# Value matmuls in two 64-row tiles, one transpose of the probabilities, and a PSUM bank shared by two stages

## The diff under test

The product of probabilities and values becomes two products of 64 rows each, one for each graph, in two banks of `ps_y`; `p_t` loses its zero halves, and one transpose over 128 partitions fills it. The copies out of `ps_y` read the two banks in the order of the graphs. To make room, layer 2's input transposes write to the projection's bank (`ps_zt`), with waits for the residual add before them. The copies of the input for the fourth pair of a group, and the copy of its values, no longer stand in the slot before.

```diff
@@ -108,7 +108,7 @@
         v_s = [sb(f"v_s{b}", [P, E]) for b in range(2)]
         t_s = sb("t_s", [P, H * NODES])
         e_s = [sb(f"e_s{b}", [P, H * NODES]) for b in range(2)]
-        p_t = sb("p_t", [P, H, 2, NODES])
+        p_t = sb("p_t", [P, H, NODES])
         y_h = sb("y_h", [P, E], FP32R)
         y_l = sb("y_l", [P, E], FP32R)
         x_res = [sb(f"x_res{b}", [P, E]) for b in range(2)]
@@ -127,9 +127,8 @@
         ps_s = pb("ps_s", [P, H * NODES])
         ps_qk = [pb(f"ps_qk{b}", [P, TOK]) for b in range(2)]
         ps_v = pb("ps_v", [P, E])
-        ps_t = pb("ps_t", [P, KT * P])
-        ps_y = pb("ps_y", [P, E])
-        ps_z = pb("ps_z", [P, E])
+        ps_zt = pb("ps_zt", [P, E])
+        ps_y = pb("ps_y", [P, 2, E])
 
         ident_in = sem("ident_in")
         const_in = sem("const_in")
@@ -236,6 +235,14 @@
                 if between is not None and layer + 1 < LAYERS:
                     between(layer + 1)
 
+        def y_of(ps):
+
+            return ps[:, :, 0:E // 2].rearrange("p b (g n) -> p b g n", g=KT)
+
+        def by_graph(y):
+
+            return y[:].rearrange("p (g b n) -> p b g n", g=KT, b=2)
+
         def v_ahead(s, plus):
@@ -352,7 +359,7 @@
 
             def transpose_x(b):
                 for t in range(KT):
-                    last = nc.tensor.transpose(ps_t[:, t * P:(t + 1) * P], x_in[b][:, t * P:(t + 1) * P], idn[:])
+                    last = nc.tensor.transpose(ps_zt[:, t * P:(t + 1) * P], x_in[b][:, t * P:(t + 1) * P], idn[:])
                 last.then_inc(t_done, 1)
 
             def qk_tile(t, par, count):
@@ -439,6 +446,7 @@
                     pe.wait_ge(ident_in, LOADED)
                     pe.wait_ge(x_loaded[s.k % 4], s.ring(AHEAD, 4))
                     pe.wait_ge(xt_kept, s.count(AHEAD))
+                    pe.wait_ge(z_ready, s.count(0) + Z_CREDIT)
                     transpose_x(s.k % 4)
@@ -448,13 +456,16 @@
                 pe.wait_ge(v_kept, s.count(1) + V_CREDIT)
                 pe.wait_ge(pt_ready, s.count(1))
                 pe.wait_ge(yl_kept, s.count(0) + YL_CREDIT)
+                pe.sem_inc(passed, 1)
                 for g in range(KT):
-                    for hh in range(HG):
-                        h = HG * g + hh
-                        last = nc.tensor.matmul(ps_y[DH * hh:DH * hh + DH, g * P:(g + 1) * P],
-                                                v_s[s.k % 2][:, DH * h:DH * h + DH],
-                                                p_t[:, h, :, :].rearrange("p b n -> p (b n)"),
-                                                start=True, stop=True)
+                    for b in range(2):
+                        rows = slice(NODES * b, NODES * b + NODES)
+                        for hh in range(HG):
+                            h = HG * g + hh
+                            last = nc.tensor.matmul(ps_y[DH * hh:DH * hh + DH, b, g * NODES:(g + 1) * NODES],
+                                                    v_s[s.k % 2][rows, DH * h:DH * h + DH],
+                                                    p_t[rows, h, :],
+                                                    start=True, stop=True)
                 last.then_inc(pv_done, 1)
                 if late:
                     next_scores(s)
@@ -466,7 +477,9 @@
                     pe.wait_ge(wp_low, s.layer + 1)
                 pe.wait_ge(yl_kept, s.count(1) + YL_CREDIT)
                 pe.wait_ge(z_ready, s.count(0) + Z_CREDIT)
-                dense(ps_z[:],
+                if s.has(AHEAD) and s.pair(AHEAD)[0] > 0:
+                    pe.wait_ge(xt_kept, s.count(AHEAD + 1))
+                dense(ps_zt[:],
                       lambda r: y_h[:, r * P:(r + 1) * P], lambda r: y_l[:, r * P:(r + 1) * P],
                       lambda r: wp_h[:, r, :], lambda r: wp_l[:, r, :]).then_inc(proj_done, 1)
@@ -555,16 +568,16 @@
             act.wait_ge(shifted, 2)
             exp(1)
 
-            def keep_next_xh(s, plus):
-
-                k = s.k + plus
-                if s.pair(AHEAD + plus)[0] > 0:
-                    act.wait_ge(t_done, s.count(AHEAD + plus + 1 - PAIRS))
-                    keep_xh((k // GROUP) % 2, k % GROUP, ps_t)
+            def keep_next_xh(s):
+
+                par, p = (s.k // GROUP) % 2, s.p
+                if s.pair(AHEAD)[0] > 0:
+                    act.wait_ge(t_done, s.count(AHEAD + 1 - PAIRS))
+                    keep_xh(par, p, ps_zt)
                 else:
-                    act.wait_ge(v_done, s.count(plus + 1))
-                    act.wait_ge(x_loaded[k % 4], s.ring(AHEAD + plus, 4))
-                    keep_xh((k // GROUP) % 2, k % GROUP, x_in[k % 4])
+                    act.wait_ge(v_done, s.count(1))
+                    act.wait_ge(x_loaded[s.k % 4], s.ring(AHEAD, 4))
+                    keep_xh(par, p, x_in[s.k % 4])
 
             def keep_tiles(s, tiles):
                 for t in tiles:
@@ -580,13 +593,13 @@
                     act.wait_ge(qk_done, TILES * PAIRS // GROUP * (s.layer + 1))
                     for half in range(2):
                         split_w_k(s.layer + 1, half)
-                if s.has(AHEAD) and s.p != GROUP - 1:
-                    keep_next_xh(s, 0)
+                if s.has(AHEAD):
+                    keep_next_xh(s)
                 if switch and s.k == UNROLL - 1:
                     act.wait_ge(v_done, PAIRS * (s.layer + 1))
                     split_w_v(s.layer + 1)
                 act.wait_ge(pv_done, s.count(1))
-                nc.scalar.copy(y_h[:], ps_y[:]).then_inc(yh_kept, 1)
+                nc.scalar.copy(by_graph(y_h), y_of(ps_y)).then_inc(yh_kept, 1)
                 if s.has(3):
                     act.wait_ge(s_done, s.count(3))
                     if s.p == GROUP - 3:
@@ -599,9 +612,6 @@
 
                     act.wait_ge(shifted, s.count(3))
                     exp(s.k % 2, (0,))
-                    if s.p == GROUP - 2 and s.has(AHEAD + 1):
-
-                        keep_next_xh(s, 1)
                     exp(s.k % 2, (1,))
 
             run_slots(act, slot, between=split_w_proj)
@@ -641,11 +651,7 @@
                 nc.vector.reciprocal(row_inv[:], row_sum[:]).then_inc(inv_ready, 1)
 
             def transpose_p(b):
-                for g in range(2):
-                    rows = slice(NODES * g, NODES * g + NODES)
-                    last = nc.vector.transpose(p_t[rows, :, g, :],
-                                               e_s[b][rows, :].rearrange("p (h c) -> p h c", h=H))
-                last.then_inc(pt_ready, 1)
+                nc.vector.transpose(p_t[:], e_s[b][:].rearrange("p (h c) -> p h c", h=H)).then_inc(pt_ready, 1)
 
             def keep_xl(par, p, src):
                 cols = slice(p * P, (p + 1) * P)
@@ -660,8 +666,6 @@
             dve.sem_inc(z_ready, Z_CREDIT)
             nc.vector.memset(k_x[:], 0.0).then_inc(zeroed, 1)
             nc.vector.memset(minus_half[:], -0.5).then_inc(mask_step, 1)
-            for b in range(2):
-                nc.vector.memset(p_t[NODES * b:NODES * b + NODES, :, 1 - b, :], 0.0).then_inc(mask_step, 1)
             for m in range(AHEAD):
                 if m in (0, GROUP):
                     half = m // GROUP
@@ -673,11 +677,11 @@
 
             dve.wait_ge(const_in, CONSTS)
             nc.vector.tensor_tensor(mask[:], adj_i[:], eye_s[:], ALU.add).then_inc(mask_step, 1)
+            dve.wait_ge(mask_step, 2)
+            nc.vector.tensor_scalar(mask[:], mask[:], 0.0, -1.0, ALU.is_gt, ALU.add).then_inc(mask_step, 1)
+            dve.wait_ge(mask_step, 3)
+            nc.vector.tensor_scalar(mask[:], mask[:], MASKED, None, ALU.mult).then_inc(mask_step, 1)
             dve.wait_ge(mask_step, 4)
-            nc.vector.tensor_scalar(mask[:], mask[:], 0.0, -1.0, ALU.is_gt, ALU.add).then_inc(mask_step, 1)
-            dve.wait_ge(mask_step, 5)
-            nc.vector.tensor_scalar(mask[:], mask[:], MASKED, None, ALU.mult).then_inc(mask_step, 1)
-            dve.wait_ge(mask_step, 6)
             dve.wait_ge(s_done, 1)
             add_mask()
             subtract_max(1, 0)
@@ -692,15 +696,10 @@
             dve.wait_ge(normed, 1)
             transpose_p(0)
 
-            def keep_next_xl(s, plus):
-
-                k = s.k + plus
-                dve.wait_ge(xh_kept, s.count(AHEAD + plus + 1))
-                keep_xl((k // GROUP) % 2, k % GROUP, ps_t if s.pair(AHEAD + plus)[0] > 0 else x_in[k % 4])
-
-            def v_early(s, plus):
-
-                return (s.k + plus) % GROUP == GROUP - 1 or v_ahead(s, plus)
+            def keep_next_xl(s):
+
+                dve.wait_ge(xh_kept, s.count(AHEAD + 1))
+                keep_xl((s.k // GROUP) % 2, s.p, ps_zt if s.pair(AHEAD)[0] > 0 else x_in[s.k % 4])
 
             def keep_v(s, plus):
                 dve.wait_ge(v_done, s.count(plus + 1))
@@ -710,18 +709,19 @@
                 b = s.k % 2
 
                 steps = s.count(1, SOFTMAX_STEPS) + 1
-                if not v_early(s, 0):
+                if not v_ahead(s, 0):
```

(14 more changed lines are left out.)

## What the kernel has to compute

```python
def layer(x, Wqkv, bqkv, Wproj, bproj, adj):          # x: 128 graphs, 64 nodes, 512
    q, k, v = heads(x @ Wqkv + bqkv)                   # 16 heads of 32
    s = q @ k.T / sqrt(32)                             # 64x64 for each graph and head
    s = where(adj + eye > 0, s, finfo.min)
    y = softmax(s) @ v
    return y @ Wproj + bproj
x = layernorm(x + layer(x, weights of layer 0, adj))
x = layernorm(x + layer(x, weights of layer 1, adj))   # all float32
```

## Where the time went without the edit

| | |
|---|---|
| median of 3 runs | 1934.13 us (1933.04 to 1934.14) |
| span of the profiled execution | 1929.5 us |
| TensorE matmul busy | 1862.1 us (97%) |
| VectorE busy | 1612.7 us (84%) |
| ScalarE busy | 1289.6 us (67%) |
| GpSimd busy | 672.8 us (35%) |
| mean granted TensorE clock | 0.993 of full speed |

### Its profile

How to read it: one execution, slowest core, us unless ns; L and a number is a source line. 1 busy time by engine, 2 the same in 40 slices (tenths; PEclk the granted TensorE clock), 3 DMA queues, 4 the chain that set the end, 5 groups by cost and what they waited for, 6 DMA issues and landing times.

```text
span 1929.5 us, 39467 instructions
## 1 busy us (share of the span) xinstructions
PE 1862.1 (97%) x14592; PEld 1421.1 (74%) x14592; DVE 1612.7 (84%) x2314; ACT 1289.6 (67%) x2059; POOL 672.8 (35%) x779
## 2 busy tenths in 40 slices
PE   7899999999999999999999999999999999999996
PEld 5677777777777777777767777777777777777774
DVE  4888888888888898887888888888788878888887
ACT  6676666666667676667767667666666666676663
POOL 1333333433333433334443333333333333333334
PEclk9999999999999999999999999999999999999998
DMA  5111111111211111112211111111121111111111
GB/s 183 34 50 56 61 50 50 66 51 50 67 50 50 67 50 50 61 56 93 94 50 50 57 60 50 56 61 50 50 66 51 50 50 57 59 50 60 40 34 45
DMA packets 63835, 112.66 MB, mean 58 GB/s; under 512 B 8768, under 2 KB 10944, under 8 KB 63680
## 3 DMA queue, kind: packets, MB, share of 16 engines
q1 hardware_dynamic: 63680, 110.27, 17.3%
HBM read 76.69 MB, written 33.55 MB: 57 GB/s over the span
## 4 chain that ended last, share of the span: by engine, by line
PE 89%; DVE 5%; ACT 3%; issue 2%; POOL 0%; DMA 0%; POOLq 0%; DVEq 0%; SPq 0%
PE ps_qk L348 13%; PE ps_qk L349 12%; PE ps_qk L350 12%; PE ps_s L375 10%; PE ps_z L348 6%; PE ps_z L350 6%; PE ps_z L349 6%; PE ps_v L348 6%; PE ps_v L349 6%; PE ps_v L350 6%; PE ps_y L454 5%; ACT e_s L505 2%; PE ps_t L355 1%; DVE xt_l L652 1%; DVE y_l L724 1%
## 5 line engine op out<-in xcount | busy, mean ns | idle before, releaser
L505 ACT ACTIVATE e_s<-t_s 32x512 f32<-32x512 f32 x1024 | 644.6, 629 | 279.3 <-DVE t_s L634 268.5
L348 PE MATMUL ps_qk<-xt_h,wqk_l 128*128 128x512 f32 x1024 | 416.6, 407 | 21.5 <-issue 11.8
L349 PE MATMUL ps_qk<-xt_l,wqk_h 128*128 128x512 f32 x1024 | 406.6, 397 | 0.0
L350 PE MATMUL ps_qk<-xt_h,wqk_h 128*128 128x512 f32 x1024 | 406.1, 397 | 0.0
L798 POOL TENSOR_SCALAR var_eps<-mean_var 128x1 f32<-128x1 f32 x128 | 29.6, 231 | 951.9 <-DVE mean_var L747 951.9
L493 ACT COPY k_x<-k_t 32x512 f32<-32x512 f32 x512 | 316.1, 617 | 41.1 <-PE ps_s L375 35.8
L755 POOL TENSOR_TENSOR e_s<-e_s,row_inv 128x1024 f32<-128x1024 f32 x128 | 246.4, 1925 | 217.8 <-DVE row_inv L641 217.8
L646 DVE STREAM_TRANSPOSE p_t<-e_s 64x1024 f32<-64x1024 f32 x256 | 316.4, 1236 | 4.5 <-POOL e_s L755 2.7
L348 PEld LDWEIGHTS ps_qk<-xt_h,wqk_l 128*128 128x128 f32 x1024 | 193.2, 189 | 88.5 <-issue 36.2
L375 PE MATMUL ps_s<-k_x,q_t 128*32 128x256 f32 x4096 | 247.1, 382 | 0.8 <-ACT q_t L482 0.8
L348 PE MATMUL ps_z<-wp_h,y_l 128*128 128x512 f32 x512 | 209.7, 409 | 29.4 <-DVE y_l L724 27.2
(11 more groups left out here) (50 smaller groups left out, 2570.2 us busy)
## 6 DMA issues: line engine op xcount, KB each, us to landing
x_in<-x_t SPq DMA_DIRECT2D x64, 256.0 KB, 2.8
x_res<-x SPq DMA_DIRECT2D x64, 256.0 KB, 2.9
hidden<-z_out SPq DMA_DIRECT2D x64, 256.0 KB, 2.1
x_in<-hidden SPq DMA_DIRECT2D x64, 256.0 KB, 2.7
x_res<-hidden SPq DMA_DIRECT2D x64, 256.0 KB, 2.7
out<-z_out SPq DMA_DIRECT2D x64, 256.0 KB, 2.1
w_stage<-wqkv SPq DMA_DIRECT2D x4, 1024.0 KB, 7.0
w_stage<-wqkv SPq DMA_DIRECT2D x4, 512.0 KB, 4.5
```

The costliest lines, as they stand in the source:

```text
L348: nc.tensor.matmul(ps, lhs_l(t), rhs_h(t), start=(t == 0), stop=False)
L349: nc.tensor.matmul(ps, lhs_h(t), rhs_l(t), start=False, stop=False)
L350: last = nc.tensor.matmul(ps, lhs_h(t), rhs_h(t), start=False, stop=(t == KT - 1))
L505: last = nc.scalar.activation(e[r_m:r_m + Q, :, nh, :], t[r_n:r_n + Q, :, mh, :], ACT.Exp, scale=SCALE)
```

## On the chip

Change in run time: +2.0%.

The changed kernel takes 1972.34 us (median of 4 runs, 1969.94 to 1978.3) against 1934.14 us for the kernel before on the same chip: 1.0204 times, 95% interval 1.0188 to 1.0221. It is 38 us slower.

What follows compares the result with a forecast made beforehand. The prediction took TensorE, busy for 97% of the span, as the bound. It summed 1934 + 51 (wait behind the late copies) - 19 (value stage) = 1966 us, and said 1960 us for an earlier exp, range 1915 to 2000.

Steps and rivals of the forecast that it cites:

- the place of the fourth pair's copies: Fourth slot of each group: copy behind both exp halves makes TensorE wait 1.7 us a group, 51 us in 30 groups.
- the low part: VectorE's step after the x_t copy in the fourth slot: 0.69 us with its hand-over, ending near 686.8.
- The value stage's gain: Value matmuls on half-height tiles: 0.3 us a slot, kept only in a group's first two slots, 19 us over 64 slots.
- The shorter transpose: Single probability transpose on VectorE: 1.24 us instead of two such records, freeing about 1.2 us a slot mostly into slack.
- the shared bank: Layer 2: adds waits for the residual add, which should be over by then; counted as nothing.
- a faster VectorE might start exp earlier: ScalarE's exp may start a little earlier; lowers the forecast from the summed 1966 us to 1960 us.

## Looking back

### Why the change made the kernel slower, and where the prediction was off

**The main cause was named rightly: the place of the fourth pair's copies.** The prediction said that behind both halves of exp the copy of the fourth pair's input would come so late that TensorE waits 1.7 us in each of 30 groups, 51 us. The trace shows 62.9 us of waits for the low part of the input where there were 9.7, so 53.2 us more: 2.14 us in a group of layer 1, 1.45 us in most groups of layer 2. Two runs show that it is the cause. With only the copies put back the changed kernel took 1914.15 us (0.990 times before) and these waits were gone; with nothing but the copies moved, in the kernel before, it took 1966.69 us (1.017 times). The same move thus costs 34 us by itself and 58 us beside the rest of the change: TensorE's waits grow by 31 us in the one case and by 44 in the other, and only in the other did the clock fall, as told next. That 51 and 53.2 us lie so close is in part luck: layer 1 came out longer and layer 2 shorter than 1.7 us. In layer 1 the low part took 1.14 us, where the prediction had 0.69 from a slot in which GpSimd was idle; here GpSimd's add of the output bias ran beside it. That this overlap is the reason was not tried by a run.

**A cost that the prediction had not: the clock.** In the stretch behind a 2.15 us wait the granted clock was 0.76 on average, with a run of matmuls at little more than half the pace (1.28 us for three, 0.70 at full speed), that is at 1.2 in place of 2.4 GHz. Ten groups of layer 1 lost about 1.5 us each in that way, 15 us. With the wait filled in layer 1 by matmuls whose results are not used, the clock was 1.00 in that stretch and the kernel took 1956.51 us, 16 us less, though the wait ended no more than 0.04 us sooner after the value matmuls began. The Trainium skill, page "TensorE: Matmul & The Clock Gate", section "What's actually happening", says that activity releases the throttle and idleness brings it back; the run with the filled wait agrees. How short an idle time is enough the traces tell: 2.13 to 2.15 us was in 10 of 14 groups, 1.45 us was in none of 14.

**The value stage's gain was taken too large.** The prediction estimated 0.3 us a slot. Between two slots without waits it is 0.09 us (2.74 to 2.65 us from the start of the scores to the next query and key tile), and 0.055 us in the third slot of a group, where the scores come last; over 96 and 32 slots that is about 10 us, where the prediction counted 19 in 64 slots. The 64 records do run quicker, 0.78 in place of 0.99 us, though not twice as quick: the last starts about 0.64 us after the first (0.86 less the 0.22 that one takes), some 10 ns from each to the next. And the change of tile height between scores and values takes 0.11 us back: the first weight load of the values sits idle for 0.41 us, which it did not when both had full height. The Trainium skill, page "TensorEngine Tiling (Array Packing)", section "Tiling Modes", says that a change of the tiling mode drains TensorE; the idle 0.41 us fits that.

**The shorter transpose did not only go into slack.** The prediction put the 1.24 us of VectorE that a single transpose saves mostly into slack, and gave the shared bank no cost. In the changed kernel no wait of the layer-2 transposes for the residual add stands in the list, so counting nothing for the bank came out right, but for a reason that it did not give: the single transpose keeps the residual add early. With the copies back, the shared bank kept and the value product and its two transposes as before, TensorE waited 22.5 us for the residual add and the kernel took 1954.54 us; with the value tiles and the single transpose 1.0 us and 1914.15 us. By the trace the transpose pays for the bank: the residual add stands behind it on VectorE, and the wait was 1.27 to 1.28 us in 15 groups, about one transpose long (1.24).

**The sum, by the traces.** The waits of TensorE rise by 40.1 us (53.2 for the low part, less 13.1 in other waits, among them the 11.8 us for which the first tile of every eighth slot stood idle without a wait that the profile shows, and which the new wait swallows); the lower clock costs 15 us; the value stage gives back 10 us: 45 us, where 38 were measured. The 7 us left over were not traced further. The prediction's 1960 us fell 12 us short, by the clock (15 us) and the value stage (9 us) above all; that it was not more is luck, since the 13 us of other waits that went were not in its sum either. It had also taken 6 us off because a faster VectorE might start exp earlier. In the fourth slot that was read, exp does start 0.3 us earlier, counted from the third slot's last query copy (7.2 us in place of 7.5), but the low part behind it took 1.14 us where the prediction had 0.69, so nothing of that reached TensorE: its next tile starts 14.3 us behind that copy, where it was 12.5.

### What to carry to other kernels

Before a copy that feeds the bounding engine is put behind a long instruction sequence of another engine, look for the moment at which that engine is free: its share of busy time (67% for ScalarE here) does not tell. A wait on TensorE should be counted with what it does to the clock; if it can't be avoided, matmuls of no use in it can pay (here six in each of 14 waits gave back 16 us). When a change bundles several edits, undo them one by one: here all but one were together worth 1%, and the one that made the order simpler cost three times that.

### What the runs showed of the hardware

- Idle times of 2.13 to 2.15 us on TensorE, between long busy stretches, brought the granted clock down in 10 of 14 cases, and the first slow matmul came 0.3 to 1.5 us after the work had begun again; idle times of 1.45 us in 14 groups of layer 2 did not.
- Halving both the rows and the columns of a matmul, on tiles that run side by side, shortened the stage from 0.99 to 0.78 us and not to half; a weight load at another tile height waited 0.41 us.
- The low part of the input, a subtraction of 128x512 elements on VectorE, took 1.13 to 1.14 us in the 14 groups of layer 1 in which a GpSimd add ran beside it for 0.59 us, and 0.68 to 0.69 us where GpSimd did nothing; in layer 2, with one input in PSUM, it took 0.69 us beside the same add. This is the kernel after, where the add had begun 0.67 us before it in layer 1; in the kernel before, where it began some 0.14 us ahead of such an add, it took 0.70 to 0.71 us in 14 slots of layer 1. No run tried it on its own.
- An idle time of TensorE for which the profile shows no wait, at the first tile of every eighth slot (12 times, 11.8 us in the kernel before), is not in the list of the changed kernel, whose wait for the low part falls at the same place, and comes back when the copies go back (12 times, 6.6 us). Its cause was not tried.
